# First-layer self attention of a decoder: its opening stretch rearranged across the engines

## The edit

The key and value weights come once (32 columns instead of 128, which were four copies of each) and are spread to the four copies by broadcast reads, in two ScalarE and two VectorE instructions. The second query chunk has a DMA and a semaphore of its own, and its low part is made by VectorE; the third chunk's low part is made by GpSimd before the loop. The second query product goes ahead of the first stack, the third to loop step 2, the fourth stays at step 12. The two half stacks of the first two chunks lie in two PSUM banks and are made together; VectorE copies three of these four out. The mask's and the identity's copies on ScalarE move, GpSimd's two copies of the identity into the picking matrices wait for the split of x, and the spins are put elsewhere: 13 at the start and 4 between the halves of the key and value product (9, then 2, before), none in the loop (8 before). The scores of units 0 to 2 come before the second chunk's stacks.

The diff, without its unchanged lines further off:

```diff
-        self.first = ctx.enter_context(nc.semaphore("w_first"))
+        self.first, self.second = (ctx.enter_context(nc.semaphore(f"w_{n}")) for n in ("first", "second"))
         self.arrived = [ctx.enter_context(nc.semaphore(f"w_arrived{i}")) for i in range(self.RAW)]
...
         if name == "a0_q":
-            return "high_act", "low_dve" if i == 0 else "low_pool"
+            return "high_act", "low_dve" if i < 2 else "low_pool"
         return ("high_dve" if name in ("a0_o", "x0_q0") else "high_act",
...
             if b == 0:
-                sp.dma_start(self.raw[:, 0, 1:], src[:, 1:]).then_inc(self.arrived[0], 16)
+                sp.dma_start(self.raw[:, 0, 1:2], src[:, 1:2]).then_inc(self.second, 16)
+                sp.dma_start(self.raw[:, 0, 2:], src[:, 2:]).then_inc(self.arrived[0], 16)
             else:
...
                 b, s = self.index[self.chunks[n][0]], n // self.CHUNKS
-                if n == 0:
-                    engine.wait_ge(self.first, 16)
-                elif n == 1 or c == 0:
+                if n < 2:
+                    engine.wait_ge((self.first, self.second)[n], 16)
+                elif n == 2 or c == 0:
                     engine.wait_ge(self.arrived[b % self.RAW], 16 * (b // self.RAW + 1))
-                    if n > 1 and s >= self.SPLIT:
+                    if n > 2 and s >= self.SPLIT:
...
     xraw = pb[:, 0:2].rearrange("p a b n -> p (a b n)").rearrange("p (c n) -> p c n", c=KT)
-    kvraw = pb[:, 2]
+    kvraw = pb[:, 2, 0].rearrange("p (c n) -> p c n", c=KT)
     pt = sb("pt", [P, 2, 4, P])
...
     YB = (SB[0], SB[1])
+    QB, KB = (XB, TB[1], XB, XB), ((XB, OB[1]), (XB, OB[1]), (XB, XB), (XB, XB))
     HALF = KT // 2
...
     m = semaphores(k, "a0", "cst cst2 kv_in x_in0 x_in1 kv_hi kv_lo x_hi x_lo kv_made kv_done kf_hi kd_done "
-                   "vt_ready vd_out cst_split zeroed picks q_ready q_hi q_lo st_ready st_out s_ready "
+                   "vt_ready vd_out cst_split zeroed picks q_ready q_hi q_lo st_ready st_act st_dve s_ready "
                    "max_done exp_done inv_done p_done t_ready out_act out_dve o_ready o_hi o_lo y_ready y_done bias_done")
...
+    stacks = [(c, i) for c in range(NCH) for i in range(2)]
+    on_dve = ((0, 1), (1, 0), (1, 1))
+    def stacked(engine, c, i):
+        done = stacks[:stacks.index((c, i)) + 1]
+        if (c, i) in on_dve:
+            engine.wait_ge(m.st_dve, sum(s in on_dve for s in done))
+        else:
+            engine.wait_ge(m.st_act, sum(s not in on_dve for s in done))
+    def replicas(part, e):
+        return part[:, :, e * STACK:(e + 1) * STACK].rearrange("p c (r d) -> p c r d", d=HD0)
+    def key_or_value(e):
+        return kvraw[:, :, e * HD0:(e + 1) * HD0].unsqueeze(2).to_broadcast([P, KT, STACK // HD0, HD0])
...
         pool.wait_ge(m.zeroed, 1)
+        pool.wait_ge(m.x_lo, 2)
         heads = k.ident[:].rearrange("p (j r) -> p j r", r=HD0).unsqueeze(2).to_broadcast([P, HPC, 2, HD0])
...
             nc.gpsimd.tensor_copy(rows[:, :, at:at + 2], heads).then_inc(m.picks, 1)
-        w.split_low(pool, "a0_q", 1)
+        w.split_low(pool, "a0_q", 2)
         for u, (c, v) in enumerate(units):
...
                                         ALU.add).then_inc(m.bias_done, 1)
-            if u in (3, 4):
-                w.split_low(pool, "a0_q", u - 1)
+            if u == 4:
+                w.split_low(pool, "a0_q", 3)
             if u in beside:
...
             act.wait_ge(m.st_ready, 2 * c)
-        nc.scalar.activation(qh[:], XB[:, 0:S], ACT.Identity, bias=cols[:, c:c + 1]).then_inc(m.q_hi, 1)
+        nc.scalar.activation(qh[:], QB[c][:, 0:S], ACT.Identity, bias=cols[:, c:c + 1]).then_inc(m.q_hi, 1)
...
         dve.wait_ge(m.q_hi, c + 1)
-        nc.vector.scalar_tensor_tensor(ql[:], XB[:, 0:S], cols[:, c:c + 1], f32(qh[:]), ALU.add,
+        nc.vector.scalar_tensor_tensor(ql[:], QB[c][:, 0:S], cols[:, c:c + 1], f32(qh[:]), ALU.add,
                                        ALU.subtract).then_inc(m.q_lo, 1)
-    def stack_out(act, c, i):
-        act.wait_ge(m.st_ready, 2 * c + i + 1)
+    def stack_out(engine, c, i):
+        engine.wait_ge(m.st_ready, 2 * c + i + 1)
         if c >= 2:
-            act.wait_ge(m.s_ready, UN * (c - 1))
-        nc.scalar.activation(qs[:, c % 2, 2 * i:2 * i + 2], XB[:].rearrange("p (a n) -> p a n", a=2),
-                             ACT.Copy).then_inc(m.st_out, 1)
+            engine.wait_ge(m.s_ready, UN * (c - 1))
+        out, bank = qs[:, c % 2, 2 * i:2 * i + 2], KB[c][i][:].rearrange("p (a n) -> p a n", a=2)
+        if (c, i) in on_dve:
+            nc.vector.tensor_copy(out, bank).then_inc(m.st_dve, 1)
+        else:
+            nc.scalar.activation(out, bank, ACT.Copy).then_inc(m.st_act, 1)
...
         act.wait_ge(m.kv_in, 16)
-        nc.scalar.activation(kvh[:], kvraw, ACT.Copy).then_inc(m.kv_hi, 1)
+        for e in range(2):
+            nc.scalar.activation(replicas(kvh, e), key_or_value(e), ACT.Copy).then_inc(m.kv_hi, 1)
         for kts, arrived in zip(halves(), x_in):
...
         act.wait_ge(m.cst, CST)
+        nc.scalar.activation(caus[:], k.later[:].unsqueeze(1).to_broadcast([P, 4, P]), ACT.Copy).then_inc(m.cst_split, 1)
+        w.split_high(act, "a0_q", 1)
         act.wait_ge(m.kv_done, 1)
         nc.scalar.activation(kfs[:], kv[0:STACK, :], ACT.Copy, scale=sign_k[0:STACK]).then_inc(m.kf_hi, 1)
+        nc.scalar.activation(k.ident_r[:], k.ident[:], ACT.Copy).then_inc(m.cst_split, 1)
         query_high(act, 0)
-        nc.scalar.activation(caus[:], k.later[:].unsqueeze(1).to_broadcast([P, 4, P]), ACT.Copy).then_inc(m.cst_split, 1)
-        nc.scalar.activation(k.ident_r[:], k.ident[:], ACT.Copy).then_inc(m.cst_split, 1)
-        w.split_high(act, "a0_q", 1)
+        w.split_high(act, "a0_q", 2)
         stack_out(act, 0, 0)
+        query_high(act, 1)
         act.wait_ge(m.zeroed, 1)
...
         last.then_inc(m.vd_out, 1)
-        stack_out(act, 0, 1)
         for u in range(UB + 8):
...
                 last.then_inc(m.exp_done, 1)
-            if u < UB and u // UN + 1 < NCH:
-                c = u // UN + 1
-                if u % UN == 1:
-                    query_high(act, c)
-                elif u % UN in (3, 5):
-                    stack_out(act, c, u % UN // 4)
-            if u in (2, 3):
-                w.split_high(act, "a0_q", u)
+            if u in (3, 2 * UN + 1):
+                query_high(act, 2 + u // UN // 2)
+            if UN <= u < UB - UN and u % UN in (3, 5):
+                stack_out(act, u // UN + 1, u % UN // 4)
+            if u == 3:
+                w.split_high(act, "a0_q", 3)
             if u >= 7 and (u - 7) % UN in (1, UN - 1):
...
         nc.vector.memset(rsum[:], 1.0)
-        dve.wait_ge(m.kv_hi, 1)
-        nc.vector.tensor_tensor(kvl[:].rearrange("p c n -> p (c n)"), kvraw.rearrange("p c n -> p (c n)"),
-                                f32(kvh[:]).rearrange("p c n -> p (c n)"), ALU.subtract).then_inc(m.kv_lo, 1)
+        for e in range(2):
+            dve.wait_ge(m.kv_hi, e + 1)
+            nc.vector.tensor_tensor(replicas(kvl, e), key_or_value(e), f32(replicas(kvh, e)), ALU.subtract).then_inc(
+                m.kv_lo, 1)
         for i, kts in enumerate(halves()):
...
         nc.vector.tensor_scalar(kv[:], SB[0][:, 0:S], bias_kv, scale_kv, ALU.add, ALU.mult).then_inc(m.kv_done, 1)
+        w.split_low(dve, "a0_q", 1, "low_dve")
...
         query_low(dve, 0)
+        stack_out(dve, 0, 1)
         maxima(dve, 0)
+        query_low(dve, 1)
         for u in range(UB + 8):
...
                 nc.vector.reciprocal(rinv[:, i % PBUF, 0:n], rsum[:, i % PBUF, 0:n]).then_inc(m.inv_done, 1)
-            if u < UB and u % UN == 1 and u // UN + 1 < NCH:
-                query_low(dve, u // UN + 1)
+            if u < 2:
+                stack_out(dve, 1, u)
+            if u in (4, 2 * UN + 1):
+                query_low(dve, 2 + u // UN // 2)
             if u >= 8 and (u - 8) % UN in (1, UN - 1):
...
-        spin(k, XB, 9)
-        pe.wait_ge(m.kv_lo, 1)
+        spin(k, XB, 13)
+        pe.wait_ge(m.kv_lo, 2)
         for i, kts in enumerate(halves()):
...
                                                 for kt in range(KT)[kts]], start=i == 0, stop=i == 1)
+            if i == 0:
+                spin(k, XB, 4)
         last.then_inc(m.kv_made, 1)
...
             w.wait(pe, "a0_q", c)
-            if c:
-                pe.wait_ge(m.st_out, 2 * c)
+            if c >= 2:
+                stacked(pe, c - 1, c - 2)
             wh, wl = w.parts("a0_q", c)
-            products(nc, XB[:, 0:S], [(wh[:, kt * P:(kt + 1) * P], wl[:, kt * P:(kt + 1) * P], k.xh[:, kt, 0:S],
+            products(nc, QB[c][:, 0:S], [(wh[:, kt * P:(kt + 1) * P], wl[:, kt * P:(kt + 1) * P], k.xh[:, kt, 0:S],
                                        k.xl[:, kt, 0:S]) for kt in range(KT)]).then_inc(m.q_ready, 1)
...
             pe.wait_ge(m.q_lo, c + 1)
-            if i:
-                pe.wait_ge(m.st_out, 2 * c + 1)
```

(39 more changed lines are left out.)

## The computation

```python
x = _layernorm(x + _L0_attn_ref(x, wq_w, wq_b, wk_w, wk_b, wv_w, wv_b, wo_w, wo_b))

def _L0_attn_ref(x, wq_w, wq_b, wk_w, wk_b, wv_w, wv_b, wo_w, wo_b):
    B, T, D = (2, 256, 512)
    H = 32
    HKV = 1
    HD = D // H
    b, t, d = x.shape
    q = (x @ wq_w.T + wq_b).reshape(b, t, H, HD)
    k = (x @ wk_w.T + wk_b).reshape(b, t, HKV, HD)
    v = (x @ wv_w.T + wv_b).reshape(b, t, HKV, HD)
    k1 = k[:, :, 0, :]
    v1 = v[:, :, 0, :]
    scores = jnp.einsum('bqhd,bkd->bhqk', q, k1) / jnp.sqrt(jnp.float32(HD))
    causal = jnp.tril(jnp.ones((t, t), dtype=bool))
    scores = jnp.where(causal, scores, -jnp.inf)
    weights = jax.nn.softmax(scores, axis=-1)
    attn = jnp.einsum('bhqk,bkd->bqhd', weights, v1)
    attn = attn.reshape(b, t, H * HD)
    return attn @ wo_w.T + wo_b
```

## Where the time went without the edit

| | before |
|---|---|
| median time | 500.26 us |
| lowest time | 498.59 us |
| the profiled execution's own time | 497.72 us |
| its span (slowest core) | 495.7 us |
| granted TensorE clock, mean of the eight cores | 0.990 to 0.997 |
| TensorE matmuls busy | 468.1 us (94% of the span) |
| GpSimd busy | 313.9 us (63%) |
| ScalarE busy | 292.4 us (59%) |
| VectorE busy | 255.7 us (52%) |
| DMA | 67.33 MB, mean 136 GB/s |

### Its profile

The page is one execution under the profiler, slowest core; times in us unless marked ns, Lnnn a source line. Parts: engine busy times, 40 slices in busy tenths (PEclk is TensorE's granted clock), DMA queues, the critical chain, the costliest instruction groups (busy, mean ns, idle before and its releaser), DMA issues.

```text
span 495.7 us, 8572 instructions; the slowest of 8 cores (492.6 to 495.7 us)
## 1 busy us (share of the span) xinstructions
PE 468.1 (94%) x3024; PEld 392.0 (79%) x3024; DVE 255.7 (52%) x596; ACT 292.4 (59%) x815; POOL 313.9 (63%) x277
## 2 busy tenths in 40 slices
PE   6889998989999998989999999999889999999984
PEld 4767664767787775769998999998768999999963
DVE  2368726365445577543564445445544364455534
ACT  2698724665655762333887676767813576766730
POOL 2298945465777683370798878787930396697850
PEclk8999999999999999999999999999999999999998
DMA  8986010795444444200077242424340275550000
GB/s 193 335 256 186 11 79 1 223 319 228 165 170 171 169 171 169 86 0 2 0 220 291 95 163 85 171 87 168 108 149 1 90 253 192 214 189 1 1 0 21
DMA packets 12105, 67.33 MB, mean 136 GB/s; under 512 B 2208, under 2 KB 2592, under 8 KB 4512
## 3 DMA queue, kind: packets, MB, share of 16 engines
q1 hardware_dynamic: 12064, 66.80, 39.6%
HBM read 66.53 MB, written 0.26 MB: 135 GB/s over the span
## 4 chain that ended last, share of the span: by engine, by line
PE 77%; DVE 7%; ACT 5%; issue 5%; DMA 3%; POOL 2%; SPq 0%; POOLq 0%; ACTq 0%
PE bank L54 49%; PE bank L1943 6%; PE bank L851 2%; PE bank L843 2%; PE bank L1965 2%; PE bank L636 2%; DMA w_raw<-in_a_wq 2%; PE bank L621 2%; ACT w_high L159 1%; DMA w_raw<-in_x_wq 1%; PE bank L884 1%; POOL w_low L173 1%; PE bank L1653 1%; PE bank L1642 1%; PE bank L609 1%
## 5 line engine op out<-in xcount | busy, mean ns | idle before, releaser
L173 POOL TENSOR_TENSOR w_low<-w_raw,w_high 128x512 fp32r<-128x512 f32 x159 | 204.1, 1305 | 56.0 <-ACT w_high L159 54.4
L159 ACT ACTIVATE w_high<-w_raw 128x512 fp32r<-128x512 f32 x152 | 86.8, 631 | 6.1 <-DMA w_raw<-in_x_wq 3.1
L54 PE MATMUL bank<-xT_high,w_high 128*128 128x256 f32 (+1 forms) x176 | 51.1, 291 | 1.5 <-DVE w_low L176 1.3
L54 PE MATMUL bank<-xT_low,w_high 128*128 128x256 f32 (+1 forms) x176 | 50.5, 287 | 0.0
L54 PE MATMUL bank<-xT_high,w_low 128*128 128x256 f32 (+1 forms) x176 | 50.5, 287 | 0.0
L1489 POOL TENSOR_TENSOR a_pb<-a_pb,a_rinv 128x512 f32<-128x512 f32 (+1 forms) x32 | 25.8, 829 | 31.5 <-DVE a_rinv L1603 31.5
L54 PEld LDWEIGHTS bank<-xT_high,w_high 128*128 128x128 f32 x176 | 33.7, 191 | 2.9 <-DVE w_low L176 2.0
L1540 ACT ACTIVATE a_pb<-bank,a_nmax 128x256 f32<-128x256 f32 x64 | 26.4, 417 | 13.5 <-DVE a_nmax L1595 12.2
L54 PEld LDWEIGHTS bank<-xT_low,w_high 128*128 128x128 f32 x176 | 33.7, 192 | 0.1
L54 PEld LDWEIGHTS bank<-xT_high,w_low 128*128 128x128 f32 x176 | 33.7, 191 | 0.0
L385 POOL TENSOR_TENSOR a_pb<-a_pb,a_rinv 128x512 f32<-128x512 f32 x24 | 25.6, 1076 | 11.2 <-DVE a_rinv L528 11.2
(11 more groups left out here) (294 smaller groups left out, 1284.2 us busy)
## 6 DMA issues: line engine op xcount, KB each, us to landing
w_raw<-in_x_wq SPq DMA_DIRECT2D x16, 1024.0 KB, 6.7
w_raw<-in_x_wo SPq DMA_DIRECT2D x16, 1024.0 KB, 5.6
w_raw<-in_a_wo SPq DMA_DIRECT2D x9, 1024.0 KB, 5.9
w_raw<-in_a_wq SPq DMA_DIRECT2D x8, 1024.0 KB, 7.6
w_raw<-in_x_wk SPq DMA_DIRECT2D x3, 1024.0 KB, 18.0
w_raw<-in_x_wv SPq DMA_DIRECT2D x3, 1024.0 KB, 5.1
w_raw<-in_f_w SPq DMA_DIRECT2D x2, 1024.0 KB, 5.1
w_raw<-in_a_wk SPq DMA_DIRECT2D x1, 1024.0 KB, 5.1
```

Of the source, the lines that this page charges most:

```text
L54: last = nc.tensor.matmul(out, lhsT, rhs, start=start and i == 0, stop=stop and i == len(passes) - 1, skip_group_check=cover)
L159: self.nc.scalar.activation(self.high[:, slot, c], raw, ACT.Copy).then_inc(self.m.high_act, 1)
L173: self.nc.gpsimd.tensor_tensor(self.low[:, slot, c], raw, f32(self.high[:, slot, c]), ALU.subtract).then_inc(self.m.low_pool, 1)
```

## Forecast, written ahead of the run

Limits in turn over the first 45 us: first query weights' load and product, full ScalarE, then TensorE. Gains of 0.8, 0, 1.5 and 1.6 us make 3.9, less 0.2 for GpSimd: 499.4 less 3.7 gives 495.7 us, range 492 to 499.5.

## On the chip

Change in run time: -1.1%.

The median went from 499.55 us to 494.24 us; the ratio is 0.9889, with a 95% interval of 0.987 to 0.9908, so 4.6 to 6.5 us were saved. The ratio leaves out two slow ones of the ten executions before (517.66 and 556.85 us), so it isn't quite the quotient of the medians.

The account below looks back on a forecast made before the run.

Parts of the forecast that it names:

- One term, ScalarE's: In ScalarE's full stretch, two stack copies of 0.49 us go to VectorE and half a microsecond of splitting goes ahead: 1.5 us.
- The opening: Before the first query weights arrive: 192 KB fewer bytes ahead of them, at 233 GB/s, bring the opening forward by 0.8 us.
- The second product ahead: Before the first stack: a faster clock would save 1.3 us on a product, the second query product takes it back; counted as nothing.
- the copy that releases TensorE: ScalarE's copy of a stack at 28.88 us, ending ScalarE's full stretch; after it TensorE was taken as the limit.
- The third product out of TensorE's stretch: The third query product leaves the stretch that TensorE limits, after ScalarE's full one: 1.6 us saved.
- GpSimd was to hold back: GpSimd's scaling and splitting (25.6 + 13.1 us) could delay the gain; one 1.3 us split leaves it, so 0.2 us off.
- The rival, a clock that falls without the loop's spins: In the loop, granted clock falls while TensorE waits for ScalarE: about 503 us; no separate chance given (over 2% slower: 0.03).

## Afterwards

### Why the prediction held, and which term of it was too small

The main cause of the gain: the stacks of the first two query chunks are ready before the scores ask for them, because the second query product was moved out of the loop into the opening and the stacks got two banks. Scores waited 2.5 us for the stacks' copies before and 0.2 us after; the stretch from the first exponential to the last value products fell from 55.4 to 50.5 us, and the whole program from 499.55 to 494.24 us. Step by step: the second query product ahead alone 0.4 us (55.0), the third one ahead as well 1.4 us (53.6), the first chunk's stacks in two banks, copied by two engines, and no spins 1.0 us (52.6, by difference), the second chunk's stacks made early and copied by VectorE 2.1 us (50.5). The steps depend on their order: with the second query product put back into the whole change, and its stacks late with it, the stretch grew by 3.9 us to 54.4 us.

The prediction said 495.7 us, a gain of 3.7 us; 5.3 us were measured. Its range, 492 to 499.5 us, holds almost any gain up to 7 us, so that the time lies in it says little of the mechanism. One term, ScalarE's, was about 2 us too small, and others that were too large made up for part of it. Step by step:

- The opening was to be 0.8 us shorter for 192 KB fewer bytes. ScalarE starts on the first query weights, for which it waits, at a mean of 9.43 us in 16 records of cores with the opening of the kernel before and at 8.68 us in 40 with the new one, 0.75 us earlier. In 16 records where only the second chunk's DMA was split off and the old load stood ahead of it, it does so at 9.00 us, so the bytes may be less than half of it. One group's records spread over 3 to 4 us, though, so neither difference is firmly shown. Not all of it reaches the loop: between the profiles before and after, the first exponential gained 0.3 us in the mean and nothing on the slowest core (19.21 and 19.18 us).
- The second product ahead was to cost what a faster clock gives back, 1.3 us, so nothing. The sum came out in the whole change, but not by that exchange: on the slowest core the first query product was no faster (2.92 us, 2.94 us before), and the first exponential still came no later. Where the clock is full the second product is nearly free in the new opening: on core 3 the first stack started 4.57 us after ScalarE began to split the first weights with it (10.08 to 14.65 us), and 4.51 us without it (10.22 to 14.73 us, the second product put back into the loop), because without it TensorE stands 0.96 us there, waiting for the two parts of the first query. With the old opening it was not free: where only this product was moved ahead, the first exponential was 1.4 us later in the mean, and the time was 500.19 us. Part of that is likely the clock, as the first query product took over 2 us on six of its cores and on three of the kernel before. Part is not: on core 3 of that kernel, at the full clock, the first stack started 5.04 us after the split began, 0.6 us later than in the kernel before (4.40 us); the two spins behind the first query product, 0.46 us, which the change takes out too, still stood there.
- What the opening did to the clock: in the old opening the first query product took over 2 us from its first matmul's start to its last's in 17 of 32 records of cores (kernels with the second product ahead among them), in the new one in 2 of 40. Where the trace has a record of a granted clock of 1.00 (2.4 GHz) for the whole product, as on core 0 before and after, these starts are 1.3 to 1.4 us apart, and 2.3 to 2.5 us where the record is 0.50 (1.2 GHz), as on core 1. For six of the 17 products of over 2 us the profile shows 1.00 as well, but there the first clock record comes no more than 0.2 us ahead of the product's last matmul, or after it, so what they were granted isn't known. The spins at the start, the smaller load and the order were not tried apart.
- The term that was mis-sized is ScalarE's: 1.5 us for two copies and a split taken off a full engine. What the stacks and the second product's place gave together is 3.5 us (0.4 + 1.0 + 2.1, with 0.2 us for the loop's spins in it). The prediction had the copy that releases TensorE in its chain, but sized the gain by the copies' load on ScalarE; the engine that makes the second chunk's copies is worth only 0.7 us (51.2 us with these two back on ScalarE, early). The rest is a wait of TensorE, whose next scores stood 1.6 us behind a copy that ScalarE reached only at step 5, behind the exponentials of units 0 to 5. It can be read directly: the scores that were held, those of unit 7, began 10.2 us after the first exponential in the kernel before, 9.6 us with the second and third products ahead, 8.6 us with the first chunk's stacks in two banks as well, and 6.7 us in the changed kernel, on all eight cores within 0.1 us. That is again 3.5 us in all; taking out the loop's spins alone brought these scores forward by 0.5 us, though the stretch by only 0.2 us. The Trainium skill says in "TensorE: Matmul & The Clock Gate", "Step-by-step: what each phase is for", that matmuls stay in program order and only weight loads are pulled ahead. By that rule a late copy stops all the products queued behind the scores too, and the trace agrees: the third query product of the kernel before began at 30.95 us, behind the scores that were held until 29.42 us.
- The third product out of TensorE's stretch was to give 1.6 us. It gave 1.4 us, in both directions: put back into the changed kernel, and added to the kernel before behind the second one. The size was right for a partly other reason: with it put back TensorE is held by the product (from the scores of unit 7 to those of unit 8 it takes 3.0 us with it between and 1.4 us without), but the chain goes through its high and low part on ScalarE and VectorE.
- GpSimd was to hold back 0.2 us. It is full from 24 to 28 us now, 4.00 of 4.00 us, but TensorE's weight loads waited no longer for its scaling than before (0.8 us from 20 to 70 us in both kernels), so no hold-back shows.
- The rival, a clock that falls without the loop's spins, did not come about: the granted clock was 1.00 from the first exponential to the last value products on all eight cores of the changed kernel, and of the kernel before with only these spins taken out, whose stretch was 0.2 us shorter.

Not tested by itself: how much of the opening is due to the smaller key and value load, the weight splits that go ahead of the loop, and the first chunk's two banks apart from VectorE's copy.

### What to carry to other kernels

When one engine runs its work in program order, ask of each wait in the chain when the thing waited for could have been ready, not only how long its last step takes: here copies of 0.5 to 0.6 us cost 2.5 us of waiting. Moving a producer ahead paid here only together with what lies between it and the consumer (product 0.4 us alone, with the stacks behind it 3.5 us), so test such parts both by taking one out of the whole and by putting one in alone. A stretch between two marks that seven or eight of eight cores show within 0.1 us tells parts apart that the whole time, with its intervals 1 to 4 us wide, cannot.

### What the runs showed of the hardware

ScalarE got the first query weights, for which it waited, between 6.57 and 10.78 us after the start, from core to core and run to run of kernels that load the same bytes within 192 KB. That is a spread of 4 us in the opening, and in all nine profiled runs the slowest core was a late one, at 9.90 us or later.

In four of 72 records of cores the granted clock fell inside the loop and the stretch was 1.2 to 1.7 us longer than on the other cores of the same run. Windows of such a core in the kernel with the second chunk's stacks made late again (core 2), and of core 0 of the same run (PE, PEld, DVE, ACT and POOL busy with counts, then granted clock, DMA share, GB/s):

```profile
24.00:28.00 4.00, 2.42 (x19) 1.84 (x20) 2.79 (x8) 4.00 (x20) 3.69 (x4) 0.90 0.95 301
28.00:32.00 4.00, 4.00 (x30) 2.74 (x29) 2.88 (x7) 3.18 (x14) 3.42 (x4) 0.68 0.86 242
```

```profile
24.00:28.00 4.00, 2.38 (x22) 1.66 (x21) 2.76 (x7) 4.00 (x20) 3.68 (x4) 1.00 0.92 287
28.00:32.00 4.00, 4.00 (x41) 2.95 (x41) 3.96 (x9) 3.87 (x18) 4.00 (x4) 1.00 0.67 205
```

TensorE was busy about the same 2.4 of 4 us on both when the clock of one of them fell, to 0.68 in the next window. It happened on two cores with spins in the loop and on two without, and on no core of the kernels before and after as profiled.
